# Sending token rows to their expert slots: a scatter into slot rows in DRAM in place of an inverse permutation and gathers

## The chip, the cores and the metric

The kernel runs on one core of one Trainium2 chip. The metric is the device time of one execution in microseconds; the figure quoted for a kernel is the median of its runs. The profile of one execution gives the start and length of each instruction in microseconds from the start of its span.

## What is computed

The reference is one transformer block over 2048 tokens (32 sequences of 64) of width 128: a cross attention with 16 heads, and then a feed-forward layer with eight experts of which each token uses one. The change touches only the second half:

```python
x = x + xattn(layernorm(x), ctx, ...)
gate_scores = softmax(layernorm(x) @ Wg + bg)          # 8 experts
top1_idx    = argmax(gate_scores)
h = silu(layernorm(x) @ W1[top1_idx] + b1[top1_idx])   # 128 -> 512
o = h @ W2[top1_idx] + b2[top1_idx]                    # 512 -> 128
x = x + o * gate_scores[top1_idx]
```

(The reference computes all eight experts and masks; the kernel computes for each token the one that it chose.)

## The kernel before

Each engine has its own program, written by hand, with semaphores between them; nothing reorders it. Attention runs in units of 256 tokens and ends with `rows`, which holds for each of 16 tiles of 128 tokens the normalised row (128 numbers) and the row to be added to (128 numbers), token by partition.

**Routing (VectorE, L769 to L789).** The router's logits give `chosen`, a one-hot mask of expert by token, and `top_weight`.

**Places (VectorE, L798 to L830).** Two small matmuls count, for each token, how many earlier tokens chose the same expert. From the counts come the number of 128-row slot tiles of each expert (`n_tiles`, `end_tile`, `base`), the token's place among those of its expert, and its slot, kept as tile and lane (`slot_parts`). There are 23 slot tiles, `SLOT_TILES = TILES + EXPERTS - 1`, enough for any split of the 2048 tokens. A slot tile holds tokens of one expert only, and some of its lanes are empty.

**Inverse (L835 to L854).** A gather needs the opposite: which token each slot holds. VectorE compares `slot_parts` with a row of numbers (`is_tile`, `in_lane`), GpSimd multiplies the first by the token's number (`in_tile`, L327), 16 TensorE matmuls of `in_lane` by `in_tile` (L1102) give the inverse in a bank, and VectorE turns it into `indices` (the row to fetch and the row to write to). While this runs TensorE multiplies zeros (`keep_warm`, L900, 6 and then 12 matmuls).

**Rows in DRAM (SyncE, L263 to L273).** `rows` goes to `token_rows` in DRAM in four transfers as the quarters are ready, and `top_weight` in a fifth.

**Experts.** GpSimd issues every indirect DMA itself: `gather(i)` (L343) fetches the 128 rows of slot tile i from `token_rows` into one of 12 buffers `got_rows`, and `scatter(i)` (L351) writes the finished rows to `out`. Its order is ten gathers ahead, then gather(i + 10) and scatter(i) in turn, then the scatters that are left: 46 indirect DMAs in all. For each slot tile TensorE transposes the rows (`turn_rows`, L1114), VectorE copies the result (L869) and the expert's first weights (L864), TensorE does the first layer (L1121), ScalarE the silu (L541), TensorE the second layer (L1130), and VectorE adds the bias (L874) and the old row times the weight (L877, which increments `out_done`). Two tiles are in work at a time.

Of the kernel before, what the change touches and what calls it, by code (L numbers as in the profile page):

```python
# [27 lines left out]
P = 128  # L28
# [18 lines left out]
ROW = 2 * D + 1  # L47
# [3 lines left out]
RING = 12  # L51
# [6 lines left out]
               ("iota", P), ("token_number", TILES), ("expert_rank", EXPERTS),  # L58
# [10 lines left out]
def build(nc, x, ctx, w_attn, g_b, out_b, w_gate, b_gate, w1, b1, w2, b2, consts, out):  # L69
    stack = ExitStack()  # L70
    with stack:
# [8 lines left out]

        token_rows = nc.dram_tensor("token_rows", [TOKENS, ROW], F32, kind="Internal").ap()

# [40 lines left out]
        rows = sb("rows", [P, TILES, 2 * D])  # L123
# [12 lines left out]
        top_weight = sb("top_weight", [P, TILES])  # L136
# [10 lines left out]
        base_chosen = sb("base_chosen", te)  # L147
        place_chosen = sb("place_chosen", te)
        first_tile = sb("first_tile", [P, TILES])
        rank = sb("rank", [P, TILES])  # L150
        rank_i = sb("rank_i", [P, TILES], I32)
        rank_parts = sb("rank_parts", [P, 2, TILES], I32)
        slot_parts = sb("slot_parts", [P, 2, TILES], F16)
# [4 lines left out]
        is_tile = sb("is_tile", [P, TILES, SLOT_TILES], F16)  # L158
        in_tile = sb("in_tile", [P, TILES, SLOT_TILES], F16)
        in_lane = sb("in_lane", [P, TILES, P], F16)  # L160
        iota_h = sb("iota_h", [P, P], F16)
        before_ones = sb("before_ones", [P, 2, P], BF16)
        no_token = sb("no_token", [P, SLOT_TILES])
        indices = sb("indices", [P, 2, SLOT_TILES], I32)
        got_rows = [sb(f"got_rows{u}", [P, ROW]) for u in range(RING)]
# [46 lines left out]
        converted, chosen_done, ranks_done, slots_done, lanes_done = map(  # L212
            sem, ("converted", "chosen_done", "ranks_done", "slots_done", "lanes_done"))
        is_tile_done, in_tile_done, inverse_done, indices_done, experts_known, targets_done = map(
            sem, ("is_tile_done", "in_tile_done", "inverse_done", "indices_done",
                  "experts_known", "targets_done"))
        rows_out, weights_out = map(sem, ("rows_out", "weights_out"))
        got = [sem(f"got{u}") for u in range(RING)]
        scattered = [sem(f"scattered{u}") for u in range(RING)]
# [14 lines left out]
        def _(sp):  # L234
# [28 lines left out]
            row_tiles = token_rows.rearrange("(t p) r -> p t r", p=P)  # L263
            for c in range(4):
                if c < EARLY:
                    sp.wait_ge(xn2_done, c + 1)
                else:
                    sp.wait_ge(last_xn2_done, 1)
                sp.dma_start(row_tiles[:, QT * c:QT * c + QT, 0:2 * D], rows[:, QT * c:QT * c + QT, :]
                             ).then_inc(rows_out, 16)  # L270
            sp.wait_ge(weight_done, 1)
            with nc.allow_non_contiguous_dma(reason="one weight per token"):
                sp.dma_start(row_tiles[:, :, 2 * D:ROW], top_weight[:, :].unsqueeze(2)).then_inc(weights_out, 16)  # L273


        @block.gpsimd
        def _(pool):
# [5 lines left out]
            for k in range(2):  # L283
                pool.memset(head_rstd[k][:, :], 0.0).then_inc(head_zeroed, 1)

# [31 lines left out]
            for c in range(4):  # L317
# [6 lines left out]
            ts = [P, TILES, SLOT_TILES]  # L324
            pool.wait_ge(late_consts_in, 16)
            pool.wait_ge(is_tile_done, 1)
            pool.tensor_tensor(in_tile[:, :, :], is_tile[:, :, :], const("token_number").unsqueeze(2).broadcast_to(ts),  # L327
                               ALU.mult).then_inc(in_tile_done, 1)


            last_row = pool.to_reg(TOKENS - 1)
            pool.wait_ge(indices_done, 1)
            pool.wait_ge(rows_out, 64)
            pool.wait_ge(weights_out, 16)

            def gather(i):
                u = i % RING
                if i >= RING:  # L340

                    pool.wait_ge(scattered[u], 16 * (i // RING))
                pool.indirect_dma_start(out=got_rows[u][:, :], out_offset=None, in_=token_rows[:, :],  # L343
                                        in_offset=bass.IndirectOffsetOnAxis(ap=indices[:, 0, i:i + 1], axis=0),
                                        bounds_check=last_row, oob_is_err=False).then_inc(got[u], 16)

            def scatter(i):
                pool.wait_ge(out_done, i + 1)
                if i == 0:
                    pool.wait_ge(targets_done, 1)  # L350
                pool.indirect_dma_start(out=out[:, :],  # L351
                                        out_offset=bass.IndirectOffsetOnAxis(ap=indices[:, 1, i:i + 1], axis=0),
                                        in_=got_rows[i % RING][:, 0:D], in_offset=None,
                                        bounds_check=last_row, oob_is_err=False).then_inc(scattered[i % RING], 16)
# [8 lines left out]
            for u in range(RING):  # L363
                pool.wait_ge(scattered[u], 16 * len(range(u, SLOT_TILES, RING)))
# [3 lines left out]
        def _(act):  # L368
# [109 lines left out]
            nc.scalar.activation(iota_h[:, :], const("iota"), ACT.Copy).then_inc(converted, 1)  # L478
# [72 lines left out]
        def _(dve):  # L551
# [221 lines left out]
            def by_quarter(a):  # L773
# [15 lines left out]
            nc.vector.reciprocal(top_weight[:, :], power_sum[:, :]).then_inc(weight_done, 1)  # L789
# [22 lines left out]
            dve.wait_ge(dve_step, placed)  # L812
            own_place = step(nc.vector.tensor_tensor(place_chosen[:, :, :], place[:, :, :], chosen[:, :, :], ALU.mult))
            dve.wait_ge(dve_step, ends)
            based = step(nc.vector.tensor_tensor(base[:, :], end_tile[:, :], n_tiles[:, :], ALU.subtract))
            dve.wait_ge(dve_step, own_place)
            ranked = step(nc.vector.tensor_reduce(rank[:, :], place_chosen[:, :, :], AX.X, ALU.add))
            dve.wait_ge(dve_step, based)
            own_base = step(nc.vector.tensor_tensor(base_chosen[:, :, :], base[:, :].unsqueeze(1).broadcast_to(te),
                                                    chosen[:, :, :], ALU.mult))  # L820
            dve.wait_ge(dve_step, ranked)
            whole = step(nc.vector.tensor_copy(rank_i[:, :], rank[:, :]))
            dve.wait_ge(dve_step, own_base)
            step(nc.vector.tensor_reduce(first_tile[:, :], base_chosen[:, :, :], AX.X, ALU.add))
            dve.wait_ge(dve_step, whole)

            step(nc.vector.tensor_scalar(rank_parts[:, 0, :], rank_i[:, :], 7, None, ALU.logical_shift_right))
            chain(nc.vector.tensor_scalar(rank_parts[:, 1, :], rank_i[:, :], P - 1, None, ALU.bitwise_and))
            nc.vector.tensor_tensor(slot_parts[:, 0, :], rank_parts[:, 0, :], first_tile[:, :], ALU.add)
            nc.vector.tensor_copy(slot_parts[:, 1, :], rank_parts[:, 1, :]).then_inc(slots_done, 1)  # L830

            dve.wait_ge(slots_done, 1)
            dve.wait_ge(converted, 3)
            ts = [P, TILES, SLOT_TILES]
            nc.vector.tensor_tensor(is_tile[:, :, :], slot_parts[:, 0, :].unsqueeze(2).broadcast_to(ts),  # L835
                                    iota_h[:, 0:SLOT_TILES].unsqueeze(1).broadcast_to(ts), ALU.is_equal
                                    ).then_inc(is_tile_done, 1)
            tl = [P, TILES, P]
            nc.vector.tensor_tensor(in_lane[:, :, :], iota_h[:, :].unsqueeze(1).broadcast_to(tl),
                                    slot_parts[:, 1, :].unsqueeze(2).broadcast_to(tl), ALU.is_equal).then_inc(lanes_done, 1)  # L840
# [3 lines left out]
                                          const("iota")[:, 0:SLOT_TILES].unsqueeze(2).broadcast_to(se),  # L844
                                          end_tile[:, :].unsqueeze(1).broadcast_to(se), ALU.is_ge))
            chain(nc.vector.tensor_reduce(tile_expert_f[:, :], past_end[:, :, :], AX.X, ALU.add))
            dve.wait_ge(inverse_done, 1)
            inverse = bank_o[0][:, 0:SLOT_TILES]

            nc.vector.tensor_scalar(indices[:, 0, :], inverse, 1.0, 0.0, ALU.subtract, ALU.max).then_inc(indices_done, 1)  # L850
            nc.vector.tensor_scalar(tile_expert[:, :], tile_expert_f[:, :], float(EXPERTS - 1), None, ALU.min
# [41 lines left out]
        def _(pe):  # L893
# [243 lines left out]
            for i in range(SLOT_TILES):  # L1137
                if i + 2 < SLOT_TILES:
                    turn_rows(i + 2, i % 2, (i + 2) % RING, (i + 2) // RING)
# [101 lines left out]
```

## Time and profile before

| what | us |
|---|---|
| median of 3 runs (190.38 to 191.55) | 191.53 |
| profiled execution: span from first to last instruction | 189.3 |

Of the profiled execution only the span is given; the median of the runs lies 2.2 us above it. In the profile PE is TensorE, PEld its weight loads, DVE is VectorE, ACT ScalarE, POOL GpSimd and SP SyncE. A timeline row gives start, length, engine, line, operation, what it wrote and read, how often, and in brackets how long the engine had been idle and what ended that. For an indirect DMA the length is that of the POOL instruction which issues it; when its data has landed is a separate figure. PEclk is the share of TensorE's 2.4 GHz that was granted.

### The profile page before, as it was taken

Reading aid. Unit: us, or ns where it says so; the run is one execution under the profiler, and the core shown is the slowest. Engines: PE = TensorE matmul, PEld = TensorE weight load, DVE = VectorE, ACT = ScalarE, POOL = GpSimd, SP = SyncE. Lnnn points to the kernel's source line nnn. Section 1 sums busy time; section 2 is a strip of 40 time slices with the busy share of each in tenths; the row PEclk is TensorE's granted clock in tenths of the full one; section 3 lists DMA queues with packets and bytes.
Section 4 is the critical chain, followed back from the end, with each engine's and each line's share of the span. In section 5 each row is a group of like instructions: output and inputs, shape, how many; then the busy total and the mean of one; then the engine's idle time right before and its main releaser. Section 6 shows DMA issues by size and latency. Waiting matters only on the chain.

```text
span 189.3 us, 4258 instructions
## 1 busy us (share of the span) xinstructions
PE 149.1 (79%) x1206; PEld 102.4 (54%) x1208; DVE 125.5 (66%) x369; ACT 101.0 (53%) x276; POOL 77.4 (41%) x87
## 2 busy tenths in 40 slices
PE   7483599999898989797999742899999999878500
PEld 2171355555555556542567320348899999868400
DVE  2579858888989797557889649824676566644300
ACT  3113977868686868699046952006645655434200
POOL 3006290303121230470020000777787887777860
PEclk9969999999999999999999996579999999999955
DMA  5971000000048930000001461034422222222100
GB/s 160 293 229 28 2 3 28 28 1 28 0 93 370 436 128 3 0 0 3 0 2 64 157 225 2 2 83 98 103 76 69 58 65 70 61 69 56 55 19 0
DMA packets 11905, 15.01 MB, mean 79 GB/s; under 512 B 3840, under 2 KB 10116, under 8 KB 11632
## 3 DMA queue, kind: packets, MB, share of 16 engines
q1 hardware_dynamic: 9760, 10.32, 16.3%
q0 software_dynamic: 1840, 4.08, 8.4%
q10 hardware_dynamic: 288, 0.40, 0.7%
q8 instruction: 8, 0.13, 0.3%
q14 instruction: 9, 0.07, 0.1%
HBM read 11.64 MB, written 3.61 MB: 81 GB/s over the span
## 4 chain that ended last, share of the span: by engine, by line
PE 38%; DVE 21%; issue 11%; ACT 10%; DMA 9%; POOL 5%; DVEq 2%; SPq 0%; ACTq 0%; POOLq 0%
PE bank_o L1130 8%; DVE sim L637 8%; PE bank_o L965 5%; PE bank_q L1121 5%; DMA got_rows<-token_rows,indices 4%; PE bank_k L1121 4%; DMA wat<-in_w_attn 4%; POOL out L351 3%; DVE xn L602 2%; PE bank_q L900 2%; DVE ret_sum L653 2%; ACT v_batches L419 2%; PE bank_s L951 2%; PE bank_t L997 1%; POOL in_tile L327 1%
## 5 line engine op out<-in xcount | busy, mean ns | idle before, releaser
L637 DVE TENSOR_TENSOR sim<-bank_s,cst 64x256 f32<-64x256 f32 x64 | 25.4, 416 | 7.9 <-PE bank_s L951 6.5
L289 POOL TENSOR_TENSOR k_sum<-k_parts 128x256 f32<-128x256 f32 x8 | 6.2, 771 | 56.5 <-DVE k_parts L610 45.5
L951 PE MATMUL bank_s<-q_heads,k_halves 128*32 128x256 f32 (+1 forms) x256 | 24.5, 488 | 3.8 <-DVE k_halves L681 3.3
L343 POOL DMA_INDIRECT got_rows<-token_rows,indices x23 | 24.0, 1044 | 7.9 <-issue 6.7
L541 ACT ACTIVATE hiddenT<-bank_q,b_all 128x128 f32<-128x128 f32 x48 | 13.8, 368 | 24.4 <-PE bank_q L1121 23.5
L351 POOL DMA_INDIRECT out<-got_rows,indices x23 | 23.6, 1026 | 7.0 <-issue 5.5
L1130 PE MATMUL bank_o<-w_all,hiddenT 128*128 x184 | 24.8, 278 | 0.5 <-DVE y_bias L874 0.5
L965 PE MATMUL bank_o<-sim,v_batches 128*32 128x256 f32 x256 | 17.9, 385 | 7.1 <-ACT v_batches L419 4.7
L1130 PEld LDWEIGHTS bank_o<-w_all,hiddenT 128*128 128x128 f32 x184 | 22.3, 191 | 0.9 <-issue 0.7
L394 ACT ACTIVATE q_heads<-q_sum,cst 128x256 f32<-128x256 f32 x46 | 19.2, 496 | 4.8 <-DVE q_sum L624 4.7
L541 ACT ACTIVATE hiddenT<-bank_k,b_all 128x128 f32<-128x128 f32 x44 | 12.5, 368 | 11.0 <-PE bank_k L1121 11.0
L951 PEld LDWEIGHTS bank_s<-q_heads,k_halves 128*32 128x32 f32 x256 | 10.2, 110 | 15.2 <-issue 11.1
L419 ACT ACTIVATE v_batches<-bank_gv,cst 64x128 f32<-64x128 f32 (+1 forms) x48 | 17.5, 365 | 0.5
L864 DVE COPY w_now<-w_all 128x512 f32 x23 | 10.8, 470 | 8.9 <-issue 3.9
L900 PE MATMUL bank_q<-warm 128*128 128x512 bf16 x31 | 12.7, 584 | 4.7 <-DVE slot_parts L830 3.2
L428 ACT ACTIVATE ret_sum<-bank_o,cst 128x128 f32<-128x128 f32 x16 | 5.9, 366 | 18.4 <-PE bank_o L965 18.4
L965 PEld LDWEIGHTS bank_o<-sim,v_batches 128*32 128x32 f32 x256 | 7.6, 109 | 14.2 <-issue 9.8
L874 DVE TENSOR_TENSOR y_bias<-bank_o,b_all 128x128 f32<-128x128 f32 x23 | 6.7, 291 | 11.6 <-PE bank_o L1130 10.7
L653 DVE SCALAR_TENSOR_TENSOR ret_sum<-bank_o,cst,ret_sum 128x128 f32<-128x128 f32 x32 | 11.1, 348 | 4.6 <-ACT ret_sum L428 4.0
L1121 PE MATMUL bank_q<-slotT,w_now 128*128 128x128 f32 x96 | 13.0, 279 | 0.7 <-DVE slotT L869 0.4
L1121 PEld LDWEIGHTS bank_q<-slotT,w_now 128*128 128x128 f32 x96 | 11.6, 192 | 1.5 <-issue 0.7
L1121 PE MATMUL bank_k<-slotT,w_now 128*128 128x128 f32 x88 | 12.2, 281 | 0.2
(139 smaller groups left out, 262.0 us busy)
## 6 DMA issues: line engine op xcount, KB each, us to landing
w_all<-in_w SPq DMA_DIRECT2D x2, 2048.0 KB, 9.9
token_rows<-rows SPq DMA_DIRECT2D x4, 512.0 KB, 3.4
x_all<-in_x SPq DMA_DIRECT2D x4, 256.0 KB, 7.2
ctx_in<-in_ctx SPq DMA_DIRECT2D x8, 128.0 KB, 2.1
cst<-in_consts SPq DMA_DIRECT2D x1, 820.0 KB, 5.3
b_all<-in_b SPq DMA_DIRECT2D x1, 512.0 KB, 12.6
wat<-in_w_attn SPq DMA_DIRECT2D x1, 448.0 KB, 6.6
cst<-in_consts ACTq DMA_DIRECT2D x1, 391.5 KB, 4.1
```

Source lines behind the costliest of these rows:

```text
L343: pool.indirect_dma_start(out=got_rows[u][:, :], out_offset=None, in_=token_rows[:, :], in_offset=bass.IndirectOffsetOnAxis(ap=indices[:, ...
L351: pool.indirect_dma_start(out=out[:, :], out_offset=bass.IndirectOffsetOnAxis(ap=indices[:, 1, i:i + 1], axis=0), in_=got_rows[i % RING][: ...
L394: last = nc.scalar.activation(q_heads[r][:, :, h, :], q_sum[r][:, :].rearrange("p (b i) -> p b i", b=UB), ACT.Copy, scale=const("head_in_h ...
L419: last = nc.scalar.activation(v_batches[r][to, :, b, f], values[frm, :, f], ACT.Copy, scale=ours[frm])
L541: last = nc.scalar.activation(hiddenT[r][:, c, :], h_bank[:, P * c:P * c + P], ACT.Silu, bias=b1_all[:, bass.ds(e * HC + c, 1)])
L637: last = nc.vector.tensor_tensor(sim[j][lanes, gp, :].rearrange("p (h i) -> p h i", i=SEQ)[:, :, queries], bank_s[gp][lanes, :].rearrange( ...
L653: ins = nc.vector.scalar_tensor_tensor(out=after.rearrange("p (b i) -> p b i", b=2), in0=products[:, :, h, :], scalar=head_mask[:, h:h + 1 ...
L900: mm(bank_q[:, :], warm[:, 0:P], warm[:, :], start=True, stop=True)
L951: last = mm(bank_s[half][at:at + HK, :].rearrange("p (h i) -> p h i", i=SEQ)[:, :, first:SEQ], k_halves[r][:, half, keys:keys + HK], q_hea ...
L965: last = mm(bank_o[j][Q * g:Q * g + Q, 256 * b:256 * b + 256], v_batches[r][:, j, b, Q * g:Q * g + Q], sim[j][:, g // 2, 256 * (g % 2):256 ...
L1121: last = mm((bank_q, bank_k)[r][:, P * c:P * c + P], w1_now[r][:, P * c:P * c + P], slotT[r][:, :], start=True, stop=True)
L1130: last = mm(bank_o[r][:, 0:D], hiddenT[r][:, c, :], w2_all[:, bass.ds((e * HC + c) * D, D)], start=(c == 0), stop=(c == HC - 1))
```

## The change

GpSimd scatters the token rows straight to their slot rows in a DRAM tensor `slot_rows` (23 x 128 rows), so that a slot tile is a plain block of rows, which SyncE loads. Each row carries its weight and its token's number (written once at the start by an iota), so that the final scatter finds its targets in the loaded tile. `slot_rows` is first filled with empty rows that carry a number past the end. The slot is computed as one number; the inverse permutation, the gathers, the ring of 12 buffers and its waits, the copies to `token_rows` and 12 of the 18 keep-warm matmuls ahead of the experts are gone. Each slot tile has a buffer of its own.

```diff
-        token_rows = nc.dram_tensor("token_rows", [TOKENS, ROW], F32, kind="Internal").ap()
+        slot_rows = nc.dram_tensor("slot_rows", [SLOT_TILES * P, ROW], F32, kind="Internal").ap()
...
             # SyncE
-            for c in range(4):
...
-                sp.dma_start(row_tiles[:, QT * c:QT * c + QT, 0:2 * D], rows[:, QT * c:QT * c + QT, :]
-                             ).then_inc(rows_out, 16)
...
+            sp.wait_ge(empty_made, 2)
+            sp.dma_start(slot_tiles, empty_row[:, :].unsqueeze(1).broadcast_to([P, SLOT_TILES, ROW])).then_inc(emptied, 16)
+            sp.wait_ge(rows_placed, 16 * TILES)
+            for i in range(SLOT_TILES):
+                sp.dma_start(got_rows[i][:, :], slot_tiles[:, i, :]).then_inc(got[i], 16)
...
             # GpSimd
+            pool.memset(empty_row[:, 0:TOKEN], 0.0).then_inc(empty_made, 1)
+            pool.memset(empty_row[:, TOKEN:ROW].bitcast(I32), NO_TOKEN).then_inc(empty_made, 1)
+            pool.iota(rows[:, :, TOKEN].bitcast(I32), [[P, TILES]], base=0, channel_multiplier=1).then_inc(numbered, 1)
...
-            AHEAD = RING - 2
-            for i in range(AHEAD):
-                gather(i)
-            for i in range(SLOT_TILES):
-                if i + AHEAD < SLOT_TILES:
-                    gather(i + AHEAD)
-                scatter(i)
...
+            pool.wait_ge(slots_done, 1)
+            for t in range(TILES):
+                pool.indirect_dma_start(out=slot_rows[:, :],
+                                        out_offset=bass.IndirectOffsetOnAxis(ap=slot[:, t:t + 1], axis=0),
+                                        in_=rows[:, t, :], in_offset=None,
+                                        bounds_check=last_slot, oob_is_err=False).then_inc(rows_placed, 16)
+            for i in range(SLOT_TILES):
                 pool.wait_ge(out_done, i + 1)
                 pool.indirect_dma_start(out=out[:, :],
-                                        out_offset=bass.IndirectOffsetOnAxis(ap=indices[:, 1, i:i + 1], axis=0),
...
+                                        out_offset=bass.IndirectOffsetOnAxis(
+                                            ap=got_rows[i][:, TOKEN:ROW].bitcast(I32), axis=0),
...
             # TensorE
-            pe.wait_ge(slots_done, 1)
+            pe.wait_ge(rows_placed, 16 * TILES)
             keep_warm(6)
-            pe.wait_ge(in_tile_done, 1)
-            pe.wait_ge(lanes_done, 1)
-            for t in range(TILES):
-                last = mm(bank_o[0][:, 0:SLOT_TILES], in_lane[:, t, :], in_tile[:, t, :],
-                          start=(t == 0), stop=(t == TILES - 1))
-            last.then_inc(inverse_done, 1)
-            keep_warm(12)
```

On VectorE, from the first tile of each expert to the wait for the dispatch, the program was this (`base` is the expert's first slot tile, `slot_parts` the token's slot as tile and lane):

```order
L810 SCALAR_TENSOR_TENSOR end_tile<-cst,n_tiles 128x8 [waits dve_step]
L813 TENSOR_TENSOR place_chosen<-place,chosen 128x128 [waits dve_step]
L815 TENSOR_TENSOR base<-end_tile,n_tiles 128x8 [waits dve_step]
L817 TENSOR_REDUCE rank<-place_chosen 128x16 [waits dve_step]
L819 TENSOR_TENSOR base_chosen<-base,chosen 128x128 [waits dve_step]
L822 CAST rank_i<-rank 128x16 [waits dve_step]
L824 TENSOR_REDUCE first_tile<-base_chosen 128x16 [waits dve_step]
L827 TENSOR_SCALAR rank_parts<-rank_i 128x16 [waits dve_step]
L828 TENSOR_SCALAR rank_parts<-rank_i 128x16
L829 TENSOR_TENSOR slot_parts<-rank_parts,first_tile 128x16 [waits dve_step]
L830 CAST slot_parts<-rank_parts 128x16
L835 TENSOR_TENSOR is_tile<-slot_parts,iota_h 128x368 [waits converted,slots_done]
```

And this is the same place now (`slot` is the slot as one whole number, `tile_expert` the expert of each slot tile):

```order
L776 SCALAR_TENSOR_TENSOR end_tile<-cst,n_tiles 128x8 [waits dve_step]
L779 TENSOR_TENSOR base<-end_tile,n_tiles 128x8 [waits dve_step]
L781 SCALAR_TENSOR_TENSOR place<-base,place 128x128 [waits dve_step]
L783 TENSOR_TENSOR place_chosen<-place,chosen 128x128 [waits dve_step]
L784 TENSOR_REDUCE slot_f<-place_chosen 128x16 [waits dve_step]
L785 CAST slot<-slot_f 128x16 [waits dve_step]
L788 TENSOR_TENSOR past_end<-cst,end_tile 128x184
L791 TENSOR_REDUCE tile_expert_f<-past_end 128x23 [waits dve_step]
L792 TENSOR_SCALAR tile_expert<-tile_expert_f 128x23 [waits dve_step]
```

After `end_tile` there are five instructions to the slot, each waiting for the one before, where there were ten, in two interleaved chains; `is_tile`, `in_lane` and the four instructions on `indices` and `no_token` behind them have no counterpart.

On GpSimd, from the last attention work on, the program was this (`gv_copied` and `ret_done` belong to attention):

```order
L321 TENSOR_TENSOR ret_gate<-retT,gateT 128x512 [waits gv_copied,ret_done] x4
L327 TENSOR_TENSOR in_tile<-is_tile,cst 128x368 [waits is_tile_done,late_consts_in]
L343 DMA got_rows<-token_rows,indices 128x257 [waits weights_out,rows_out,indices_done]
L343 DMA got_rows<-token_rows,indices 128x257 x10
L351 DMA out<-got_rows,indices 2048x128 [waits targets_done,out_done]
L343 DMA got_rows<-token_rows,indices 128x257
L351 DMA out<-got_rows,indices 2048x128 [waits out_done]
L343 DMA got_rows<-token_rows,indices 128x257 [waits scattered0]
```

And now, to the end of its program (the last seven buffers lie in `gateT`, which attention has done with):

```order
L308 TENSOR_TENSOR ret_gate<-retT,gateT 128x512 [waits gv_copied,ret_done] x4
L320 DMA slot_rows<-rows,slot 2944x258 [waits xn2_done,last_xn2_done,weight_done,slots_done,numbered,emptied]
L320 DMA slot_rows<-rows,slot 2944x258 x15
L326 DMA out<-got_rows 2048x128 [waits out_done] x16
L326 DMA out<-gateT 2048x128 [waits out_done] x7
```

There were 46 indirect DMAs, gathers and scatters in turn; there are 16 ahead of all expert work and 23 behind it, one for each finished tile.

On TensorE, between the counting matmuls and the first layer of the first slot tile, there now stands this (`got0` is the landing of the first slot tile):

```order
L1033 MATMUL bank_k<-chosen,before_ones 128x128
L838 MATMUL bank_q<-warm 128x512 [waits rows_placed]
L838 MATMUL bank_q<-warm 128x512 x5
L1045 MATMUL bank_s<-cst,got_rows 128x128 [waits got0,slotT_copied,experts_known,expert_w_in]
L1052 MATMUL bank_q<-slotT,w_now 128x128 [waits silu_done,w1_copied,slotT_copied]
```

The six keep-warm matmuls wait for the landing of all 16 scatters, where they waited for the slots.

## Rows read from the trace of the kernel before

**Rows 1.** The page: span, and busy time, share and instructions of each engine.

```profile
span 189.3 us, 4258 instructions
PE 149.1 (79%) x1206; PEld 102.4 (54%) x1208; DVE 125.5 (66%) x369; ACT 101.0 (53%) x276; POOL 77.4 (41%) x87
```

**Rows 2.** The timeline of POOL from 115 us to the end of its work.

```profile
122.44 1.21 POOL L343 DMA_INDIRECT got_rows<-token_rows,indices  x1 [1.24 <-DVE indices L850]
123.96 1.01 POOL L343 DMA_INDIRECT got_rows<-token_rows,indices  x1 [0.30 <-issue]
...
178.95 0.98 POOL L351 DMA_INDIRECT out<-got_rows,indices  x1 [0.30 <-DVE got_rows L877]
...
182.81 0.98 POOL L351 DMA_INDIRECT out<-got_rows,indices  x1 [0.30 <-issue]
```

**Rows 3.** Stretches of the expert stage: busy time, instructions, PEclk, DMA share, GB/s.

```profile
130.00:163.00 33.00, 32.58 (x279) 31.41 (x278) 21.00 (x64) 18.72 (x67) 25.46 (x25) 1.00 0.29 76
163.00:179.00 16.00, 11.73 (x95) 10.60 (x93) 7.70 (x23) 6.29 (x23) 12.24 (x13) 1.00 0.24 58
```

**Rows 4.** The timeline of DVE in the expert stage: bias and final sum of a tile.

```profile
130.92 0.29 DVE L874 TENSOR_TENSOR y_bias<-bank_o,b_all 128x128 f32<-128x128 f32 x1 [1.26 <-PE bank_o L1130]
...
132.84 0.29 DVE L874 TENSOR_TENSOR y_bias<-bank_o,b_all 128x128 f32<-128x128 f32 x1 [0.34 <-PE bank_o L1130]
...
163.37 0.29 DVE L874 TENSOR_TENSOR y_bias<-bank_o,b_all 128x128 f32<-128x128 f32 x1 [0.33 <-PE bank_o L1130]
...
174.71 0.29 DVE L874 TENSOR_TENSOR y_bias<-bank_o,b_all 128x128 f32<-128x128 f32 x1 [0.77 <-PE bank_o L1130]
...
178.18 0.29 DVE L874 TENSOR_TENSOR y_bias<-bank_o,b_all 128x128 f32<-128x128 f32 x1 [1.01 <-PE bank_o L1130]
178.51 0.35 DVE L877 SCALAR_TENSOR_TENSOR got_rows<-y_bias,got_rows 128x128 f32<-128x128 f32 x1
```

**Rows 5.** The timeline of DVE from the routing to the indices.

```profile
113.51 0.29 DVE L784 TENSOR_REDUCE best_rank<-rank_of_top 128x16 f32<-128x128 f32 x1
113.83 0.29 DVE L785 TENSOR_TENSOR chosen<-rank_of_top,best_rank 128x128 bf16<-128x128 f32 x1
...
116.06 0.17 DVE L810 TENSOR_TENSOR_SCAN end_tile<-cst,n_tiles 128x8 f32<-128x8 f32 x1
...
117.31 0.17 DVE L828 TENSOR_SCALAR rank_parts<-rank_i 128x16 int32<-128x16 int32 x1
117.51 0.17 DVE L829 TENSOR_TENSOR slot_parts<-rank_parts,first_tile 128x16 f16<-128x16 int32 x1
117.60 0.17 DVE L830 CAST slot_parts<-rank_parts 128x16 f16<-128x16 int32 x1
...
121.97 0.18 DVE L850 TENSOR_SCALAR indices<-bank_o 128x23 int32<-128x23 f32 x1 [0.18 <-PE bank_o L1102]
```

**Rows 6.** DMA landing: gathers, final scatters, then a plain load by SP (median).

```profile
DMA to landing us min/median/max: 2.8/3.2/4.0
DMA to landing us min/median/max: 2.1/2.3/3.5
ctx_in<-in_ctx SPq DMA_DIRECT2D x8, 128.0 KB, 2.1
```

**Rows 7.** The timeline of PE ahead of the experts, and its first tile.

```profile
117.83 2.74 PE L900 MATMUL bank_q<-warm 128*128 128x512 bf16 x6 [3.19 <-DVE slot_parts L830]
...
126.22 0.27 PE L1114 MATMUL bank_s<-cst,got_rows 128*128 128x128 f32 x1
```

**Rows 8.** Stretches ahead of the experts, columns as in rows 3.

```profile
122.00:125.00 3.00, 2.91 (x7) 1.06 (x7) 1.35 (x6) 0.00 (x0) 2.22 (x2) 0.50 0.15 44
...
126.00:129.00 3.00, 2.55 (x17) 1.80 (x16) 0.87 (x3) 0.82 (x4) 2.26 (x3) 1.00 0.41 100
```

**Rows 9.** Line L864 on DVE: copies of first-layer weights, ns min/median/max.

```profile
L864 DVE COPY w_now<-w_all x23: 426/427/692, 123.5 to 173.5; 128x512 f32 x23
```

**Rows 10.** The timeline of SP: the last issue before the transfers of rows.

```profile
56.23 0.59 SPq L261 DMA_DIRECT2D b_all<-in_b  x1
```

More of the change, by code:

```diff
@@ L50 @@
 ACT_PLANES = 6
-RING = 12
 NO_TOKEN = 1 << 16
@@ L156, in build @@
         tile_expert = sb("tile_expert", [P, SLOT_TILES], I32)
[L158 to L161, printed above, removed]
         before_ones = sb("before_ones", [P, 2, P], BF16)
-        no_token = sb("no_token", [P, SLOT_TILES])
-        indices = sb("indices", [P, 2, SLOT_TILES], I32)
-        got_rows = [sb(f"got_rows{u}", [P, ROW]) for u in range(RING)]
+        kept = TOKENS // ROW
+        got_rows = [sb(f"got_rows{i}", [P, ROW]) for i in range(SLOT_TILES - kept)]
+        got_rows += [gateT[:, ROW * i:ROW * i + ROW] for i in range(kept)]
         slotT = [sb(f"slotT{r}", [P, P]) for r in range(2)]
@@ L211, in build @@
         below_done, powers_done, weight_done = map(sem, ("below_done", "powers_done", "weight_done"))
[L212 to L219, printed above, removed]
+        converted, chosen_done, ranks_done, slots_done, experts_known = map(
+            sem, ("converted", "chosen_done", "ranks_done", "slots_done", "experts_known"))
+        numbered, empty_made, emptied, rows_placed, scattered = map(
+            sem, ("numbered", "empty_made", "emptied", "rows_placed", "scattered"))
+        got = [sem(f"got{i}") for i in range(SLOT_TILES)]
         slotT_done, slotT_copied, w1_copied = map(sem, ("slotT_done", "slotT_copied", "w1_copied"))
@@ L261, in _ @@
             sp.dma_start(b2_all[:, :], b2.partition_broadcast(P)).then_inc(expert_w_in, 16)
-            row_tiles = token_rows.rearrange("(t p) r -> p t r", p=P)
-            for c in range(4):
[L265 to L268, printed above, removed]
-                sp.dma_start(row_tiles[:, QT * c:QT * c + QT, 0:2 * D], rows[:, QT * c:QT * c + QT, :]
-                             ).then_inc(rows_out, 16)
-            sp.wait_ge(weight_done, 1)
-            with nc.allow_non_contiguous_dma(reason="one weight per token"):
-                sp.dma_start(row_tiles[:, :, 2 * D:ROW], top_weight[:, :].unsqueeze(2)).then_inc(weights_out, 16)
+            slot_tiles = slot_rows.rearrange("(t p) r -> p t r", p=P)
+            sp.wait_ge(empty_made, 2)
[3 more added lines that the diff above has]
+                sp.dma_start(got_rows[i][:, :], slot_tiles[:, i, :]).then_inc(got[i], 16)
         @block.gpsimd
@@ L333, in _ @@
[L333 to L345, printed above, removed]
@@ L818, in _ @@
[L818 to L824, printed above, removed]
@@ L825, in _ @@
[L825 to L832, printed above, removed]
@@ new lines, in _ @@
+            chain(nc.vector.scalar_tensor_tensor(out=place[:, :, :], in0=base[:, :].unsqueeze(1).broadcast_to(te),
+                                                 scalar=float(P), in1=place[:, :, :], op0=ALU.mult, op1=ALU.add))
+            chain(nc.vector.tensor_tensor(place_chosen[:, :, :], place[:, :, :], chosen[:, :, :], ALU.mult))
+            chain(nc.vector.tensor_reduce(slot_f[:, :], place_chosen[:, :, :], AX.X, ALU.add))
+            nc.vector.tensor_copy(slot[:, :], slot_f[:, :]).then_inc(slots_done, 1)
@@ L848, in _ @@
-            inverse = bank_o[0][:, 0:SLOT_TILES]
-            nc.vector.tensor_scalar(indices[:, 0, :], inverse, 1.0, 0.0, ALU.subtract, ALU.max).then_inc(indices_done, 1)
             nc.vector.tensor_scalar(tile_expert[:, :], tile_expert_f[:, :], float(EXPERTS - 1), None, ALU.min
                                     ).then_inc(experts_known, 1)
-            chain(nc.vector.tensor_scalar(no_token[:, :], inverse, 0.0, float(NO_TOKEN), ALU.is_equal, ALU.mult))
-            nc.vector.scalar_tensor_tensor(out=indices[:, 1, :], in0=no_token[:, :], scalar=-1.0, in1=inverse,
-                                           op0=ALU.add, op1=ALU.add).then_inc(targets_done, 1)
@@ L1188, in constants @@
         "ones": np.ones((P, P)),
-        "iota": np.tile(p, (P, 1)),
-        "token_number": P * np.arange(TILES)[None, :] + p[:, None] + 1,
+        "iota": np.tile(np.arange(SLOT_TILES), (P, 1)),
         "expert_rank": np.tile(EXPERTS - np.arange(EXPERTS), (P, 1)),
```

76 lines of the change are left out of this document (28 added, 48 removed).

## The prediction

> **What bounds the kernel now.** I began with the page's head. POOL is busy for 41% of the span, the least of the engines, and PE for 79% [rows 1]; by these averages POOL is no bound. So I went on to the timeline of POOL, because the change takes instructions from it and gives it others. There the reader is to see a column of indirect DMAs with an idle time of 0.30 us between them that nothing but issue ends: the first starts at 122.44, the last at 182.81 [rows 2]. That is 46 instructions, 23 gathers and 23 scatters, at (182.81 - 122.44) / 45 = 1.34 us each. From 122 us to the end of its work POOL never rests.
>
> Next came the stretches of the expert stage. From 130 to 163 us PE is busy for 32.58 of 33.00 us; from 163 to 179 for 11.73 of 16.00 [rows 3]. So in the first part TensorE sets the pace and POOL keeps up thanks to the ten gathers that run ahead; in the second the lead is used up and TensorE waits for gathers. The bias rows of VectorE show the same per tile. There are 23 of them. The 17th starts at 163.37 and the first at 130.92, so a tile takes 32.45 / 16 = 2.03 us while PE sets the pace; from the 17th to the 21st (174.71) it is 11.34 / 4 = 2.84 us; the last two tiles, where no new tile is begun, take (178.18 - 174.71) / 2 = 1.74 [rows 4]. The last sum ends at 178.51 + 0.35 = 178.86 [rows 4], yet the last scatter starts only at 182.81 [rows 2]: POOL still has four scatters in its queue. After that start come 189.3 - 182.81 = 6.5 us of landing and closing.
>
> Last I read the way into this stage, since that is what the change rewrites: the slots are known at 117.60 + 0.17 = 117.77, the indices at 121.97 + 0.18 = 122.15 [rows 5], the first gather starts at 122.44 [rows 2], and the first transpose of gathered rows at 126.22 [rows 7].
>
> **The change part by part.** The sum is made on the profiled execution, from its first transpose onward, and the difference is added to the median of the runs, 191.53, which lies 2.2 us above that span of 189.3 [rows 1].
>
> *The slots.* Up to `end_tile` (116.06 [rows 5]) nothing changes. Behind it stand five dependent instructions. A small one follows the one that it waits for by 0.20 (L829 after L828), one over 128 numbers by 0.32 (L785 after L784) [rows 5]. So `base` at 116.26, `place` at 116.46, `place_chosen` at 116.78, the sum at 117.10, the slot at 117.42, ended 0.17 later at 117.59. The first scatter follows by 122.44 - 122.15 = 0.29: 117.88. That is 4.56 before the first gather; all that the inverse cost is gone, its matmuls and GpSimd's multiplication with it.
>
> *The 16 scatters.* This is the large term. Where ten gathers ran ahead and a tile could start as soon as its own gather had landed, now no slot tile can be read until all 16 scatters have landed, as any of them may hold any slot's row. The first instruction of such a run holds POOL for 123.96 - 122.44 = 1.52 us, and the later ones 0.98 to 1.01 and 0.30 of issue [rows 2]; I take 1.30. The 16th starts at 117.88 + 1.52 + 14 x 1.30 = 137.60. The bounds are 1.28 (0.98 + 0.30) and 1.52 for all of them: -0.3 and +3.1 us.
>
> *Its landing.* No row shows a scatter of rows as wide as these. A final scatter, half as wide, lands 2.1 to 3.5 us after its issue, median 2.3; a gather of the same width 2.8 to 4.0, median 3.2 [rows 6]. I take 3.0, nearer to the gather because of the width: 140.60. Bounds -0.9 and +1.0.
> The Trainium skill (DMA: Bandwidth & Descriptors, Anatomy of one DMA — SWDGE (gpsimd) path) says that the fixed part of a DMA, some 2 us, is mostly the wait until the last byte is confirmed in the target memory, longest for DRAM, and it adds the bytes at 436 GB/s. For 132,096 bytes this gives an estimate of 2.3 us, and the forecast would be 0.7 us lower; the final scatters, whose median is 2.3, agree. The rule speaks against the change in kind: two round trips through DRAM now stand one behind the other.
>
> *The load.* SyncE waits for the same landing and then issues a plain load of the tile; a load of about its size lands after 2.1 us [rows 6]. Beside it TensorE does six keep-warm matmuls, which took 2.74 at the low clock [rows 7]. The longer hides the other: with a tenth for the wait, the first transpose starts at 140.60 + 2.84 = 143.44. If a load takes the 4.0 of the slowest gather, add 1.2. The first transpose was at 126.22: **+17.2 us**.
>
> *The clock.* TensorE has nothing to do from the counting matmuls to 140.6. In the kernel before, the granted clock after such a rest was 0.50 (1.2 GHz) and still was in 122 to 125 us, during keep-warm work, and 1.00 (2.4 GHz) in 126 to 129, from the first tile on [rows 8]. Six keep-warm matmuls are left where there were 18, so the first tiles may start at 0.50. If the clock is up by the first transpose this costs nothing; if it stays down for what were 126.22 to 130.92 us, about 4 us of PE work takes twice as long, +4. I take **+1.5**, nearer to nothing, as keep-warm work also precedes it here.
>
> *The expert stage.* POOL issues one scatter a tile, 1.3 us against a pace of 2.03, so TensorE no longer waits for it; loads come from SyncE, all issued at the start. The four tiles that took 2.84 then take 2.03: 4 x 0.81 = **-3.2**.
>
> *The end.* POOL has no queue left when the last sum ends; the last scatter starts 0.09 behind it, as in the row at 178.95 [rows 2], where it started 182.81 - 178.86 = 3.95 behind it: **-3.9**. From there on the same 6.5 us.
>
> *What lies beside other work.* The fill of `slot_rows` (3.04 MB) is queued behind SyncE's last weight load, issued by 56.82 [rows 10], and needed at 117.88. Even at the 76 GB/s of the expert stage [rows 3] it takes 40 us of these 61: nothing. The copies of rows to DRAM go; no step of the path waited for them. The two fills and the iota stand at POOL's start, where it idles. If the fill were late, every scatter would be late with it.
>
> Sum: 17.2 + 1.5 - 3.2 - 3.9 = **+11.6 us**, so 191.53 + 11.6 = **203.1**.
>
> **The rivals.**
> *Collisions go (201.1).* POOL now issues half as often during the experts, and VectorE's weight copies, mostly 427 ns but up to 692 [rows 9], may no longer be held up by it. The quickest tiles, such as the second (132.84 - 130.92 = 1.92 [rows 4]), would be the rule: 20 tiles at 0.10 less, 2 us gained. Against it: PE is busy for nearly all of the 33 us [rows 3], so there is hardly idle time to win.
> The Trainium skill (SBUF — State Buffer, SBUF: two separate sides) says that a VectorE copy of fp32 within SBUF and GpSimd's writing of descriptors shut each other out for a whole instruction. The trace agrees so far as the copies' lengths go, 427 to 692 ns. By it the 16 scatters, during which VectorE copies little, run at their shortest, and the sum is 0.3 lower.
>
> *Late landings (209).* Sixteen scattered writes in a row, of 2 MB, are a load that the trace does not have. If each takes the 1.52 of the first and the last lands a microsecond later, with the load at 4.0, the sum grows by 3.1 + 1.0 + 1.2 = 5.3, to 208.4, and a low clock through the first tiles adds part of 2.5: 209. For it: gathers have landed as late as 4.0 [rows 6]. Against: the back-to-back pace hardly varies [rows 2].
>
> *Not slower (191 or less).* One mechanism could do it: the scatters ahead of the experts being issued far faster than gathers are, because POOL's time per DMA is not its own work but a wait that a write into DRAM does not have. What is left of the loss then shrinks by 14 x (1.30 - p) for a price p each. It is gone at 11.6 / 14 = 0.83 less, p = 0.47. The rows of the final scatters, which also write into DRAM, show 0.98 + 0.30 [rows 2], and so speak against it plainly.
>
> **How the numbers follow.** The forecast 0.70, collisions 0.15, late landings 0.11, not slower 0.04. The single bounds, each taken alone, reach from 203.1 - 2.0 (collisions) or - 1.5 (clock) up to + 3.1 (pace), + 2.5 (clock), + 1.2 (load) and + 1.0 (landing). Two or three of them together on a side are unlikely but not rare, so the range is 199.8 to 208.0. A measurement of this kernel can tell about 1%, 1.9 us, from no change. All cases but the last end above 193.4: slower 0.96. The last case's 0.04 is split evenly: 0.02 for no difference that shows, 0.02 for faster.
>
> **What would show it right or wrong.** In the changed profile: the first indirect DMA at about 117.9 and the 16th near 137.6; the first transpose at 143 to 144, with PEclk at 0.50 for long before it; no idle PE for want of rows afterwards and tiles at 2.0 us to the end; the last scatter within half a microsecond of the last sum. It is wrong if scatters come at another pace than 1.3, if the first transpose starts before 141 or after 147, or if the tiles' pace moves by more than 0.1.

## The result and the profile after

The changed kernel takes 202.08 us (median of 4 runs, 201.44 to 203.35) against 191.43 for the kernel before, a ratio of 1.061 with a 95% interval of 1.056 to 1.066: slower by 10.65 us. The forecast was 203.1. The profiled execution took 202.06 us, with a span of 199.4 against 189.3 [rows 1].

The page's head, in the columns of [rows 1]:

```profile
span 199.4 us, 4199 instructions
PE 145.0 (73%) x1180; PEld 101.7 (51%) x1180; DVE 120.5 (60%) x359; ACT 100.7 (50%) x275; POOL 65.8 (33%) x82
```

Every engine is busy for less time than before and the kernel is slower: busy time was not what decided.

The timeline of POOL, to be read beside [rows 2]:

```profile
118.00 1.14 POOL L320 DMA_INDIRECT slot_rows<-rows,slot  x1 [21.63 <-DVE slot L785]
119.45 0.98 POOL L320 DMA_INDIRECT slot_rows<-rows,slot  x1 [0.30 <-issue]
...
137.43 0.98 POOL L320 DMA_INDIRECT slot_rows<-rows,slot  x1 [0.30 <-issue]
149.45 0.98 POOL L326 DMA_INDIRECT out<-got_rows  x1 [11.04 <-DVE got_rows L815]
...
191.93 0.98 POOL L326 DMA_INDIRECT out<-gateT  x1 [0.96 <-DVE gateT L815]
193.60 0.98 POOL L326 DMA_INDIRECT out<-gateT  x1 [0.69 <-DVE gateT L815]
```

There are 16 scatters from 118.00 to 137.43, 1.28 us apart behind the first. Then POOL rests for 11 us, and from there on it waits for VectorE before each of its 23 final scatters, idle for 0.69 us and more, where 0.30 us separated one indirect DMA from the next in the kernel before.

The landing of the 16 scatters, as in [rows 6], and PE's timeline behind it, as in [rows 7]:

```profile
DMA to landing us min/median/max: 2.5/2.6/3.3
```

```profile
140.09 2.74 PE L838 MATMUL bank_q<-warm 128*128 128x512 bf16 x6 [25.98 <-DMA slot_rows<-rows,slot]
142.62 0.42 PE L1045 MATMUL bank_s<-cst,got_rows 128*128 128x128 f32 x1
143.42 2.08 PE L1052 MATMUL bank_q<-slotT,w_now 128*128 128x128 f32 x8 [0.38 <-DVE slotT L807]
```

TensorE sat idle for 26 us until the 16th scatter had landed. Its first transpose starts at 142.62, where it was 126.22. The first layer of the first tile takes 2.08 us, at the low clock that the next rows show.

Stretches, with the columns of [rows 3] (of the last three numbers the first is PEclk):

```profile
116.00:130.00 14.00, 0.00 (x0) 0.00 (x0) 2.63 (x9) 0.00 (x0) 9.25 (x10) 0.50 0.21 76
...
144.00:145.00 1.00, 1.00 (x7) 1.00 (x6) 0.00 (x0) 0.00 (x0) 0.00 (x0) 0.50 1.03 252
145.00:146.00 1.00, 0.92 (x5) 0.52 (x3) 0.25 (x2) 0.35 (x2) 0.00 (x0) 0.61 0.81 208
146.00:147.00 1.00, 0.90 (x8) 0.91 (x8) 0.54 (x3) 0.79 (x4) 0.00 (x0) 1.00 0.48 151
...
175.00:190.00 15.00, 15.00 (x129) 14.71 (x129) 9.53 (x30) 7.98 (x28) 6.84 (x8) 1.00 0.10 33
```

The granted clock is 0.50 (1.2 GHz) through the rest and the beginning of the first tile, and 1.00 (2.4 GHz) from 146 us. At the end PE is busy for 15.00 of 15.00 us, where it was 11.73 of 16.00 [rows 3].

VectorE's timeline: the chosen experts and the slot, a copy of weights, then first, 21st and last tile, as in [rows 4, 5]:

```profile
113.31 0.29 DVE L751 TENSOR_TENSOR chosen<-rank_of_top,best_rank 128x128 bf16<-128x128 f32 x1
...
116.92 0.17 DVE L785 CAST slot<-slot_f 128x16 int32<-128x16 f32 x1
...
119.85 0.43 DVE L802 COPY w_now<-w_all 128x512 f32 x1 [0.34 <-issue]
...
148.50 0.29 DVE L812 TENSOR_TENSOR y_bias<-bank_o,b_all 128x128 f32<-128x128 f32 x1 [1.36 <-PE bank_o L1061]
...
189.04 0.29 DVE L812 TENSOR_TENSOR y_bias<-bank_o,b_all 128x128 f32<-128x128 f32 x1 [0.34 <-PE bank_o L1061]
...
192.65 0.29 DVE L812 TENSOR_TENSOR y_bias<-bank_o,b_all 128x128 f32<-128x128 f32 x1 [0.99 <-PE bank_o L1061]
192.98 0.35 DVE L815 SCALAR_TENSOR_TENSOR gateT<-y_bias,gateT 128x128 f32<-128x128 f32 x1
```

The first 20 intervals take 40.54 us, 2.03 a tile: the pace of the first part of the kernel before, now kept to the end. The last sum ends at 193.33 and the last scatter follows 0.27 later.

Between the two traces, the ten microseconds of the span therefore lie here:

| stretch | before | after | difference | forecast |
|---|---|---|---|---|
| to the first transpose of gathered rows | 126.22 | 142.62 | +16.4 | +17.2 |
| from there to the first bias | 4.70 | 5.88 | +1.2 | +1.5 |
| first to last bias | 47.26 | 44.15 | -3.1 | -3.2 |
| last sum to last scatter | 3.95 | 0.27 | -3.7 | -3.9 |
| last scatter to the end of the span | 6.5 | 5.8 | -0.7 | 0 |
| sum | | | +10.1 | +11.6 |

The medians are 10.65 us apart, 0.5 more than these spans: the profiled execution took 2.7 us more than its span, where the median before lies 2.2 above the profiled one.

### The profile page after: what moved, and what is told of

The parts are those of the page before. It is cut to its first block, busy times and chain, and to the rows that moved or that the text cites. A ratio compares the mean times of both kernels' runs of the same rounds, so it can differ in the third digit from the quotient of the medians.

```text
span 199.4 us, 4199 instructions
## 1 busy us (share of the span) xinstructions
PE 145.0 (73%) x1180; PEld 101.7 (51%) x1180; DVE 120.5 (60%) x359; ACT 100.7 (50%) x275; POOL 65.8 (33%) x82
## 4 chain that ended last, share of the span: by engine, by line
PE 42%; DVE 20%; issue 12%; ACT 9%; POOL 8%; DMA 4%; DVEq 2%; ACTq 0%; POOLq 0%
PE bank_o L1061 11%; POOL slot_rows L320 7%; DVE sim L603 7%; PE bank_q L1052 6%; PE bank_k L1052 6%; PE bank_o L903 4%; DVE xn L568 3%; DMA x_all<-in_x 2%; DVE ret_sum L619 2%; ACT v_batches L386 2%; PE bank_s L889 1%; PE bank_q L838 1%; PE bank_t L935 1%; PE bank_s L1045 1%; DMA slot_rows<-rows,slot 1%
## 5 line engine op out<-in xcount | busy, mean ns | idle before, releaser
L603 DVE TENSOR_TENSOR sim<-bank_s,cst 64x256 f32<-64x256 f32 x64 | 25.5, 416 | 7.9 <-PE bank_s L889 6.5
L838 PE MATMUL bank_q<-warm 128*128 128x512 bf16 x21 | 8.6, 581 | 27.2 <-DMA slot_rows<-rows,slot 26.0
L326 POOL DMA_INDIRECT out<-got_rows x16 | 15.6, 976 | 27.1 <-DVE got_rows L815 27.1
L320 POOL DMA_INDIRECT slot_rows<-rows,slot x16 | 15.8, 990 | 26.2 <-DVE slot L785 21.6
L807 DVE COPY slotT<-bank_s 128x128 f32<-128x128 f32 x23 | 6.5, 285 | 25.3 <-PE bank_s L1045 25.2
L838 PEld LDWEIGHTS bank_q<-warm 128*128 128x128 bf16 x21 | 2.6, 133 | 31.3 <-DMA slot_rows<-rows,slot 26.3
L889 PEld LDWEIGHTS bank_s<-q_heads,k_halves 128*32 128x32 f32 x256 | 10.1, 109 | 15.2 <-issue 11.1
L802 DVE COPY w_now<-w_all 128x512 f32 x23 | 10.2, 446 | 8.7 <-PE bank_k L1052 3.2
L1052 PE MATMUL bank_q<-slotT,w_now 128*128 128x128 f32 x96 | 14.1, 293 | 0.4 <-DVE slotT L807 0.4
## 6 DMA issues: line engine op xcount, KB each, us to landing
w_all<-in_w SPq DMA_DIRECT2D x2, 2048.0 KB, 10.1
slot_rows<-empty_row SPq DMA_DIRECT2D x1, 2967.0 KB, 24.3
```

Of the source, the lines that this page charges most:

```text
L320: pool.indirect_dma_start(out=slot_rows[:, :], out_offset=bass.IndirectOffsetOnAxis(ap=slot[:, t:t + 1], axis=0), in_=rows[:, t, :], in_of ...
L326: pool.indirect_dma_start(out=out[:, :], out_offset=bass.IndirectOffsetOnAxis(ap=got_rows[i][:, TOKEN:ROW].bitcast(I32), axis=0), in_=got_ ...
L603: last = nc.vector.tensor_tensor(sim[j][lanes, gp, :].rearrange("p (h i) -> p h i", i=SEQ)[:, :, queries], bank_s[gp][lanes, :].rearrange( ...
L838: mm(bank_q[:, :], warm[:, 0:P], warm[:, :], start=True, stop=True)
L889: last = mm(bank_s[half][at:at + HK, :].rearrange("p (h i) -> p h i", i=SEQ)[:, :, first:SEQ], k_halves[r][:, half, keys:keys + HK], q_hea ...
L1052: last = mm((bank_q, bank_k)[r][:, P * c:P * c + P], w1_now[r][:, P * c:P * c + P], slotT[r][:, :], start=True, stop=True)
```

## The experiments

The theory was that the count of POOL's instructions decides: 16 scatters at 1.28 us each, all of them ahead of the first tile, are the loss, and 46 - 39 = 7 instructions fewer in all are won back at the end. The rivals were the low clock, the two round trips through DRAM, and that TensorE bounds the expert stage in any case.

**Fewer scatters (two kernels).** The loop over the 16 token tiles stops after 8, or after 4:

```diff
-            for t in range(TILES):
+            for t in range(8):      # 4 in the second kernel; the waits for rows_placed likewise
                 pool.indirect_dma_start(out=slot_rows[:, :],
```

> The changed kernel with only the first 8 of the 16 scatters into slot rows; the other eight token tiles are left out, so half of the tokens get no result. Theory (POOL's issue of the scatters, 1.284 us each, is on the path): the first transpose comes 8 x 1.284 = 10.3 us earlier, at 132.3, and the time falls by 10.3 to 191.8 us, level with the kernel before. Rival (the loss is the two DRAM round trips and the low clock, both still there): 200 us or more.

> The changed kernel with only 4 of the 16 scatters; twelve token tiles are left out. Theory: 12 x 1.284 = 15.4 us off, 186.7 us, faster than the kernel before by 2 to 3%; the slope between 16, 8 and 4 scatters is a straight 1.28 us each. Rival (DRAM round trips and low clock): 200 us or more.

PE's timeline with 8 scatters, and then with 4:

```profile
130.45 2.74 PE L838 MATMUL bank_q<-warm 128*128 128x512 bf16 x6 [16.38 <-DMA slot_rows<-rows,slot]
132.99 0.42 PE L1045 MATMUL bank_s<-cst,got_rows 128*128 128x128 f32 x1
```

```profile
124.73 2.74 PE L838 MATMUL bank_q<-warm 128*128 128x512 bf16 x6 [10.71 <-DMA slot_rows<-rows,slot]
127.26 0.42 PE L1045 MATMUL bank_s<-cst,got_rows 128*128 128x128 f32 x1
```

The first transpose moves from 142.62 to 132.99 and 127.26: 15.36 us for 12 scatters, 1.28 each. (The step to 8 is 9.6 and that to 4 is 5.7, since with 8 scatters the last one landed 3.3 us after its issue, and 2.7 and 2.8 us with 16 and 4.) The times are 191.58 us, a ratio to the kernel before of 1.001 (0.997 to 1.005), and 185.05 us, 0.968 (0.961 to 0.974). Eight scatters bring the kernel level with the one before, as expected; four gain 1.6 us more than expected, of which about 1.0 lies after the last scatter (182.3 of span, last scatter at 177.50); its cause was not tried. Both kernels still have the low clock in their first tile (5.7 and 5.5 us from the first transpose to the first bias) and both round trips, so neither of those is the ten microseconds.

**TensorE kept busy through the scatters.**

```diff
-            pe.wait_ge(rows_placed, 16 * TILES)
-            keep_warm(6)
+            pe.wait_ge(slots_done, 1)
+            keep_warm(84)
+            pe.wait_ge(rows_placed, 16 * TILES)
+            keep_warm(8)
```

> The changed kernel with 84 keep-warm matmuls from the slots on and 8 behind the landing, in place of 6 behind it: TensorE works through the scatters. Theory (the low clock costs 1.2 us of the first tiles and the six matmuls a little more): granted clock 1.00 at the first transpose, first transpose at about 142.2, 1.2 to 1.7 us off, 200.6 us. Rival (the low clock is what costs the ten us): 4 us off or more, 198 or less.

A stretch of its windows, and PE's first transpose:

```profile
140.00:142.00 2.00, 1.90 (x8) 0.70 (x8) 0.00 (x0) 0.00 (x0) 0.00 (x0) 1.00 0.48 120
```

```profile
140.00 1.90 PE L838 MATMUL bank_q<-warm 128*128 128x512 bf16 x8 [2.10 <-DMA slot_rows<-rows,slot]
142.27 0.30 PE L1047 MATMUL bank_s<-cst,got_rows 128*128 128x128 f32 x1 [0.37 <-DMA got_rows<-slot_rows]
```

The clock is 1.00, the first bias comes at 147.01 in place of 148.50, and the time is 200.48 us, a ratio to the kernel before of 1.050 (1.043 to 1.058). Of these 1.49 us 0.33 are no gain, since the first scatter of this execution starts that much sooner (117.67 against 118.00). From the first transpose to the first bias it takes 4.74 us, where it was 5.88 at the low clock and 4.70 in the kernel before. So the low clock is worth about 1.2 us of the ten. The first transpose now waits for the load: the 2.3 us from its issue (139.97) to the transpose had been hidden behind the six keep-warm matmuls.

**The kernel before without its final scatters.**

```diff
+            for i in range(SLOT_TILES):           # SyncE
+                sp.wait_ge(out_done, i + 1)
+                sp.dma_start(to, got_rows[i % RING][:, 0:D]).then_inc(scattered[i % RING], 16)
...
             for i in range(SLOT_TILES):           # GpSimd
-                if i + AHEAD < SLOT_TILES:
-                    gather(i + AHEAD)
-                scatter(i)
+                gather(i)
```

> The kernel before with its 23 final scatters as plain stores by SP, in slot order, so that the last step of the computation, the way back to token order, is left out (seven tiles go to a spare tensor); POOL then has 23 gathers only. Theory (46 indirect DMAs on POOL bound the kernel before from the first gather to the last scatter): gathers never make TensorE wait, the last sum ends at 175.6 and the time falls by 3.2 + 3.7 to 184.5 us; so much the change wins back. Rival (TensorE bounds the stage anyway): within 1.5 us of 191.4.

The same stretches as [rows 3], and the last sum:

```profile
130.00:163.00 33.00, 32.71 (x284) 31.99 (x283) 21.17 (x67) 18.88 (x66) 17.36 (x17) 1.00 0.43 106
163.00:175.00 12.00, 10.01 (x85) 9.55 (x84) 6.36 (x20) 5.72 (x20) 0.00 (x0) 1.00 0.12 34
```

```profile
174.01 0.35 DVE L877 SCALAR_TENSOR_TENSOR got_rows<-y_bias,got_rows 128x128 f32<-128x128 f32 x1
```

The time is 181.67 us, 0.952 of the kernel before (0.945 to 0.959): 9.1 us gained where 6.9 were expected. Between the two profiled executions the span is 10.7 shorter (178.6 against 189.3); the one profiled here was the quickest of its four, at 180.55. The last sum ends at 174.36, 4.5 earlier: 3.6 of it lies between the 17th and the 21st tile, now 1.94 us each, where 3.2 were expected, and 0.5 is only an earlier first bias (130.43 against 130.92). The queue of scatters (3.95) goes, and the closing is 2.3 shorter, since from the last sum to the end of the span now pass 4.2 us in place of 6.5 behind the last scatter. So POOL did bound the later part of the expert stage and the end of the kernel before, and the rival (TensorE bounds it anyway) falls.

**What one scatter is made of.** Each scatter takes 64 rows in place of 128:

```diff
-                                        out_offset=bass.IndirectOffsetOnAxis(ap=slot[:, t:t + 1], axis=0),
-                                        in_=rows[:, t, :], in_offset=None,
+                                        out_offset=bass.IndirectOffsetOnAxis(ap=slot[0:P // 2, t:t + 1], axis=0),
+                                        in_=rows[0:P // 2, t, :], in_offset=None,
```

> The changed kernel with 16 scatters of 64 rows each in place of 128, so that half of the tokens are left out. It tells what the 0.98 us of one scatter are made of. If they are a price per row: 0.49 + 0.30 us each, the 16th scatter 7.4 us earlier, 194.7 us. If they are a price per instruction: 1.28 each as before, 202 us.

The timeline of POOL:

```profile
122.48 0.91 POOL L320 DMA_INDIRECT slot_rows<-rows,slot  x1 [0.30 <-issue]
```

It takes 0.91 us in place of 0.98, with the same 0.30 of issue: the price is by instruction, and 64 rows are worth 0.07 us of it. The time is 199.84 us, a ratio of 1.048 (1.043 to 1.053), 2.2 below the 202 expected. The sixteen scatters make 1.0 of this (18.43 us from the first to the start of the last, in place of 19.43); the rest comes behind them, 0.3 at the last one's landing, 0.4 in the first tile and 0.4 in the others. The width plays no part either, as the final scatters, half as wide, take the same 0.98 in the changed kernel.

**A quicker inverse for the kernel before.** This was to be a version that beats both, by starting the first gather earlier:

```diff
+            for t in range(TILES):
+                last = nc.vector.tensor_scalar(in_tile[:, t, :], iota_h[:, 0:SLOT_TILES], slot_parts[:, 0, t:t + 1],
+                                               const("token_number")[:, t:t + 1], ALU.is_equal, ALU.mult)
...
+            for t in range(TILES):
+                last = nc.vector.tensor_scalar(in_lane[:, t, :], iota_h[:, :], slot_parts[:, 1, t:t + 1], None, ALU.is_equal)
```

> The kernel before with a quicker inverse, all of it computed: in_tile by 16 fused VectorE instructions in place of VectorE's compare and GpSimd's multiplication, in_lane by 16 VectorE instructions with a scalar per token in place of one over 2048 numbers. From the lengths of such instructions the first gather should start 0.5 to 1.2 us earlier. Theory (POOL's 46 indirect DMAs run without a rest from the first gather to the end, so the end follows the first gather one for one): the last scatter and the time move by the same amount, 190.2 to 190.9 us. Rival (TensorE's pace sets the end): the last sum and the time stay.

In the kernel before the same steps were these, two on VectorE and one beside them on GpSimd:

```profile
117.80 0.54 DVE L835 TENSOR_TENSOR is_tile<-slot_parts,iota_h 128x368 f16<-128x368 f16 x1
118.26 2.28 DVE L839 TENSOR_TENSOR in_lane<-iota_h,slot_parts 128x2048 f16<-128x2048 f16 x1
```

```profile
118.49 2.72 POOL L327 TENSOR_TENSOR in_tile<-is_tile,cst 128x368 f16<-128x368 f16 x1 [21.61 <-DVE is_tile L835]
```

VectorE's timeline in this kernel, and POOL's first and last instruction:

```profile
117.07 3.23 DVE L833 TENSOR_SCALAR in_tile<-iota_h,slot_parts,cst 128x23 f16<-128x23 f16 x16
120.21 2.69 DVE L838 TENSOR_SCALAR in_lane<-iota_h,slot_parts 128x128 f16<-128x128 f16 x16
```

```profile
124.21 1.21 POOL L340 DMA_INDIRECT got_rows<-token_rows,indices  x1 [28.05 <-DVE indices L849]
...
184.34 0.98 POOL L348 DMA_INDIRECT out<-got_rows,indices  x1 [0.30 <-issue]
```

It missed: the 16 short instructions for `in_tile` take 3.23 us, 0.20 each, where VectorE spent 0.54 and GpSimd worked beside it, and those for `in_lane` take 2.69 in place of 2.28. The first gather comes 1.77 us later, not earlier. The time is 193.34 us, 1.014 of the kernel before (1.009 to 1.019). The end does follow the first gather: first gather 1.77 later, last scatter 1.53 later, span 1.6 longer. With a later start the rival would move too, so this tells the two apart only by size: the first transpose comes 2.28 later (128.50), and a stage paced by TensorE would end as much later, but the last sum ends 1.35 later (180.21).

**The start of the first scatter (two kernels, one run each).** The first scatter starts at 118.00, 0.91 us after the slot is written (116.92 + 0.17), where the first gather started 0.29 after its indices. The first kernel holds back VectorE's next instructions:

```diff
+            dve.wait_ge(first_placed, 16)
             se = [P, SLOT_TILES, EXPERTS]
```

> The changed kernel with VectorE's three instructions on the experts of the slot tiles (past_end and the two behind it) held back until the first scatter has landed. In the changed kernel the first scatter started 0.91 us after the slot was written, where a gather started 0.29 us after its indices. Theory: those VectorE instructions keep GpSimd from starting; the first scatter then starts 0.3 us after the slot, and the 16th 0.6 us earlier. Rival (GpSimd's own start, whatever VectorE does): 0.9 us as before. The time itself moves by less than one run can tell.

The timeline there:

```profile
118.13 0.17 DVE L787 CAST slot<-slot_f 128x16 int32<-128x16 f32 x1
119.21 1.15 POOL L322 DMA_INDIRECT slot_rows<-rows,slot  x1 [21.63 <-DVE slot L787]
```

The gap is 0.91 again, so those three instructions are not its cause. The second kernel waits for the slots ahead of the other five things:

```diff
+            pool.wait_ge(slots_done, 1)
             pool.wait_ge(emptied, 16)
             pool.wait_ge(numbered, 1)
             pool.wait_ge(weight_done, 1)
             pool.wait_ge(xn2_done, EARLY)
             pool.wait_ge(last_xn2_done, 1)
-            pool.wait_ge(slots_done, 1)
```

> The changed kernel with GpSimd waiting for the slots first and then for the five things that are long done (the fill, the token numbers, the weights, the rows), in place of last. Theory: GpSimd works through its waits one by one after the slot, whatever VectorE does, and prepares the DMA only behind the last one; by the order alone the gap from the slot's end to the first scatter should stay at 0.9 us. Rival (the last wait in the list is the dear one, the earlier ones are passed while it idles): the gap changes, to 0.3 or to over 1.2 us. The time moves by less than one run can tell.

```profile
116.60 0.17 DVE L785 CAST slot<-slot_f 128x16 int32<-128x16 f32 x1
...
117.06 1.14 POOL L320 DMA_INDIRECT slot_rows<-rows,slot  x1 [21.02 <-DVE slot L785]
```

These rows of its timeline give 0.29: the order of the waits alone makes 0.62 us, and the theory of that run fell. Why the wait that comes last in the list costs more is open; the rows, of one run each, show only that it does. In that execution nothing of it reached the first transpose, which came 25.5 us after the slot, as it does in the changed kernel: the 16th scatter landed 3.1 us after its issue, in place of 2.7.

## Why the prediction was right

The forecast of +11.6 us stands against a measured +10.65, and each of its terms has the right sign. Two steps missed, the start of the scatters and their landing, and the first transpose came at 142.62, ahead of the 143 to 144 that was to show it right. By its own steps:

- *POOL, with the lowest share of busy time, is the bound of the kernel before.* Shown by the run without final scatters: 9.1 us faster with POOL relieved (and the way back to token order left out). The expected 6.9 was too little because the closing behind plain stores was 2.3 shorter too.
- *The 16 scatters.* The term that decides, and shown by the runs with 8 and 4: 1.28 us each against 1.30. From the first to the start of the last it took 19.43 us against 19.72.
- *The slots.* Here a step missed. The slot was indeed written 0.2 us sooner after the counts, but the first scatter was to follow by 0.29 and followed by 0.91. That it did not show in the sum was luck: everything ahead came some 0.5 us earlier in this execution (`chosen` at 113.31 against 113.83 [rows 5]), and this start differs from one execution to the next (112.98 to 114.52 in the runs of the changed kernel and its variants).
- *Its landing.* Forecast 3.0, measured 2.6: taken too near the gather's. The Trainium skill (DMA: Bandwidth & Descriptors, Anatomy of one DMA — SWDGE (gpsimd) path), from whose figures the estimate was 2.3, was closer by a little; the measured value lay between.
- *The load.* Hidden behind the six matmuls, as forecast; these held the first transpose back by 2.53 us (140.09 to 142.62) and not by 2.84. Where it is bare the load takes 2.3.
- *The clock.* +1.2 in the trace against +1.5, and the run that keeps the clock up is 1.1 quicker there (4.74 against 5.88).
- *The expert stage and the end.* -3.1 and -3.7 against -3.2 and -3.9.
- *The closing.* Taken as unchanged, it was 0.7 shorter; with the landing (0.4) this is most of the 1.5 us between forecast and span. Its cause was not tried.
- *The fill of `slot_rows`.* Forecast as nothing, and so it was: issued at 56.41, it had landed 24.3 us later, long before 118.00.

Of the rivals, late landings did not come: 2.5 to 3.3. Collisions went in part and did not matter: in the kernel before four of the 23 copies of weights took 0.60 us or more and now two do, up to 665 ns, yet tiles took 2.03 us before and after. In the changed kernel a copy lies wholly inside a scatter (0.43 from 119.85, beside 0.98 from 119.45), and 18 more inside final scatters of 0.98, with neither of the two longer than its like, so the Trainium skill's rule (SBUF — State Buffer, SBUF: two separate sides) that the two shut each other out for a whole instruction does not show there. The two long copies both begin some 0.6 us into a final scatter; what lengthens them was not tried. *Not slower* needed a scatter at 0.47 us; it took 1.28.

What went where, then: the inverse and seven indirect DMAs were saved, but 16 of the remaining 39 moved from beside TensorE's work to ahead of it. The gather lets the first tile start after one DMA; a scatter lets no tile start before all 16. No version found here beats both kernels while computing everything. The run with 4 scatters suggests one that might, with 12 scatters issued before the last slots are known; it was not tried, and the routing that they need is known only at 113.6 us (the end of `chosen`).

## What to carry to other kernels

Count what must be finished before the first consumer can start, not what is issued in all: a gather gives its first result after one instruction, a scatter after its last. On an engine that issues indirect DMAs price them by instruction, here 1.28 us for 128 rows of 512 or 1032 bytes and 1.21 for 64 rows, and look for the back-to-back column in its timeline, since the busy share (41% over the span) hides that such an engine bounds a stage. Work taken from an engine in the stage where it is the bound pays at once, but only if it is not put in front of that stage.

## What was not expected of the hardware

- Where in a list of waits the late one stands made 0.29 (first) or 0.91 us (last) until the first indirect DMA.
- An indirect DMA of 64 rows took 0.91 us and one of 128 rows 0.98.
- Sixteen VectorE instructions over 23 numbers, each with two scalars per partition, took 0.20 us each, no less than those over 128 numbers with one scalar (2.69 / 16 = 0.17).
